# The last head group of a quantised cross-attention by token tile, its normalisation on GpSimd, and the out-projection between the last value products

**Profiler page.** The page is one execution under the profiler, slowest core; times in us unless marked ns, Lnnn a source line. Parts: engine busy times, 40 slices in busy tenths (PEclk is TensorE's granted clock), DMA queues, the critical chain, the costliest instruction groups (busy, mean ns, idle before and its releaser), DMA issues.

```text
span 1083.1 us, 16600 instructions
## 1 busy us (share of the span) xinstructions
PE 988.3 (91%) x5718; PEld 499.6 (46%) x5719; DVE 643.7 (59%) x1140; ACT 500.8 (46%) x1072; POOL 460.8 (43%) x352
## 2 busy tenths in 40 slices
PE   5999999879998888998999689999999999999993
PEld 2334444324333333343344356555556556566551
DVE  4895676599998888998899646731111111111146
ACT  2022222369999898998999732111212212212110
POOL 1043333237888787787777700072111111111165
PEclk9999999989999999999999878999999999999996
DMA  9931332588999999999787544053546645643155
GB/s 316 227 97 78 109 105 82 122 169 153 192 189 195 201 194 185 205 203 165 130 136 113 91 168 165 1 204 117 185 155 227 212 173 221 218 170 135 48 159 154
DMA packets 264496, 172.45 MB, mean 159 GB/s; under 512 B 239344, under 2 KB 239344, under 8 KB 262128
## 3 DMA queue, kind: packets, MB, share of 16 engines
q1 hardware_dynamic: 250016, 124.67, 49.3%
q0 software_dynamic: 14416, 46.94, 13.3%
HBM read 68.67 MB, written 44.63 MB: 105 GB/s over the span
## 4 chain that ended last, share of the span: by engine, by line
PE 50%; POOL 21%; DVE 13%; issue 8%; ACT 5%; DMA 2%; SPq 0%; POOLq 0%; DVEq 0%; ACTq 0%
PE ps L685 17%; POOL arena_a L1344 16%; PE ps L705 10%; PE ps L553 6%; PE ps L530 5%; PE ps L570 4%; ACT arena_a L859 3%; DVE span_max L1044 3%; POOL expert_in L1356 2%; PE ps L655 2%; PE ps L612 2%; POOL expert_in L1348 2%; PE ps L715 1%; DVE v_q L1265 1%; PE ps L696 1%
## 5 line engine op out<-in xcount | busy, mean ns | idle before, releaser
L1044 DVE TENSOR_REDUCE span_max<-ps 128x1 f32<-128x481 f32 (+2 forms) x400 | 351.4, 904 | 34.7 <-PE ps L570 28.0
L859 ACT ACTIVATE arena_a<-ps,exp_bias,q_step 128x962 uint8<-128x962 f32 (+1 forms) x288 | 329.9, 1156 | 35.0 <-PE ps L570 15.0
L1344 POOL CAST arena_a<-arena_a 128x3072 bf16<-128x3072 uint8 x100 | 274.3, 2748 | 115.6 <-DMA arena_a<-arena_a 110.2
L570 PE MATMUL ps<-arena_a,q_t 128*128 128x481 bf16 (+1 forms) x864 | 223.1, 372 | 18.6 <-DVE span_max L1044 8.9
L685 PE MATMUL ps<-arena_a,xt 128*128 x544 | 172.3, 459 | 1.7 <-issue 1.7
L1203 DVE TENSOR_TENSOR proj_d<-ps,proj_f 128x352 f32<-128x352 f32 x48 | 25.1, 524 | 205.5 <-ACT proj_f L894 205.4
L705 PE MATMUL ps<-arena_a,proj_r 128*128 (+3 forms) x288 | 134.0, 602 | 0.7 <-ACT proj_r L900 0.7
L900 ACT COPY proj_r<-ps 128x128 f32<-128x128 f32 x144 | 28.4, 270 | 227.1 <-PE ps L696 227.1
L570 PEld LDWEIGHTS ps<-arena_a,q_t 128*128 128x128 bf16 x864 | 62.2, 97 | 147.3 <-ACT arena_a L859 67.2
L685 PEld LDWEIGHTS ps<-arena_a,xt 128*128 128x128 f32 x544 | 100.5, 190 | 61.1 <-issue 17.8
L612 PE MATMUL ps<-v_q,arena_a 128*128 128x32 bf16 (+1 forms) x2400 | 80.2, 180 | 22.7 <-POOL arena_a L1344 20.7
(11 more groups left out here) (168 smaller groups left out, 958.5 us busy)
## 6 DMA issues: line engine op xcount, KB each, us to landing
arena_a<-in_w_up SPq DMA_DIRECT2D x18, 1408.0 KB, 6.4
arena_a<-in_w_down SPq DMA_DIRECT2D x18, 768.0 KB, 8.4
key_parts<-parts SPq DMA_DIRECT2D x23, 512.0 KB, 2.6
expert_in<-proj_r POOLq DMA_DIRECT2D x42, 256.0 KB, 3.6
xt<-expert_in POOLq DMA_DIRECT2D x36, 256.0 KB, 3.0
expert_out<-xt POOLq DMA_DIRECT2D x34, 256.0 KB, 2.3
arena_a<-in_ctx_t SPq DMA_DIRECT2D x3, 1536.0 KB, 13.7
expert_out<-proj_r POOLq DMA_DIRECT2D x17, 256.0 KB, 3.0
```

Source lines behind the costliest of these rows:

```text
L570: last = mm(ps[:, bank + b, 0:w], q_t[:, head, t * P:(t + 1) * P], k_t[head % NK][:, a:a + w], start=True, stop=True)
L859: nc.scalar.activation(halves[:, :, a:a + w], ps[:, bank:bank + 2, 0:w], ACT.Exp, bias=exp_bias[:, n % 2:n % 2 + 1], scale=step_of, accum_ ...
L1044: v.tensor_reduce(span_max[:, n % 2, j:j + 1], ps[:, bank:bank + len(blocks), 0:w], AX.XY, ALU.max).then_inc(s_max, 1)
L1344: p.tensor_copy(p_t[n % NPT].rearrange("p c q -> p (c q)").rearrange("p (j i) -> p j i", j=2), pt_u8[n % NT8].rearrange("p (i j) -> p j i" ...
```

**Old kernel.**

- runs: 1081.62, 1083.51, 1084.2 us; median 1083.51
- profiled execution: 1084.69 us, of which the span is 1083.1
- mean granted TensorE clock: 0.975 of full speed
- TensorE / VectorE / ScalarE / GpSimd busy: 91% / 59% / 46% / 43% of the span
- loop over attention tiles: from about 220 to 615 us
- attention's end to the logits: 614.9 to 671.9 us
- experts: from 671.9 us to the end

**Reference program.**

```python
x_n = layernorm(x)
q, k, v = heads(x_n @ Wq + bq), heads(ctx @ Wk + bk), heads(ctx @ Wv + bv)   # 16 heads of 32
q, k, v = fake_quant(q), fake_quant(k), fake_quant(v, over keys)             # steps of amax / 127
p = softmax(q @ k.T)                       # 16 heads x 800 x 2888
p = fake_quant_unsigned(p, over keys)      # steps of row max / 255
x = x + tanh(g0) * (merge_heads(p @ v) @ Wp + bp)
x_n = layernorm(x)
scores = softmax(x_n @ Wg.T)               # 16 experts in 4 groups, best 4 of the best 2 groups
x = x + tanh(g1) * (sum of 4 routed experts + shared experts)(x_n)
```

**Change tried.** The last group's tiles come in another order. Its heads 12 and 13 are taken head by head as before. Then heads 14 and 15 are taken together: tile 0 of both, tile 1 of both, the stacked tail, and tiles 2 to 5 of both (`LAST_PLACES`). So the token tiles become complete one after another, at tiles 88, 90, 93, 95, 97 and 99 of the loop, and the tails at 91.

- VectorE sums and inverts the exponential sums of a complete token tile three tiles later, inside its loop (`invert_tile`, `invert_tails`); that of the last token tile after the loop.
- GpSimd bounds the inverse and scales the token tile (`normalise`), after its cast at tiles 91, 93, 94 (tails), 96, 98 (token tiles 3 and 4) and 99 (token tile 5).
- `v_step` is multiplied into the out-projection's weights instead: GpSimd scales the four chunks of `wp_sb` in place after its casts at tiles 12 to 15. ScalarE's copies of transposed tiles become one instruction each.
- TensorE leaves its loop three tiles earlier and has the last three value products written out, with the attention transposes and the first out-projections between them. The transposes of the normed tiles go to banks 5 and 6; router products come later than before, and the last ones together.
- ScalarE's copies follow the same order.

In the diff, lines of "..." are cuts; the semaphores `s_wps`, `s_inv` and `s_low` are new.

```diff
+        LAST = (NG - 1) * GT
+        HEADWISE = (HG - 2) * (T - 1)
+        LAST_PLACES = [(NG - 1, (NG - 1) * HG + i // (T - 1), i % (T - 1)) for i in range(HEADWISE)]
+        for t in range(T - 1):
+            LAST_PLACES += [(NG - 1, H - 2, t), (NG - 1, H - 1, t)]
+            if t == 1:
+                LAST_PLACES.append((NG - 1, None, T - 1))
         def tile_place(n):
+            if n >= LAST:
+                return LAST_PLACES[n - LAST]
             g, r = divmod(n, GT)
             return (g, None, T - 1) if r == GT - 1 else (g, g * HG + r // (T - 1), r % (T - 1))
+        COMPLETE = [LAST + LAST_PLACES.index((NG - 1, H - 1, t)) for t in range(T - 1)]
+        LAST_TAIL = LAST + LAST_PLACES.index((NG - 1, None, T - 1))
+        INV_LAG = 3
+        INV_ORDER = sorted([(n, t) for t, n in enumerate(COMPLETE)] + [(LAST_TAIL, None)], key=lambda a: a[0])
...
-            def transpose_tile(src, t, done, copied, base):
+            def transpose_tile(src, t, done, copied, base, bank=0):
                 if t >= 2:
                     pe.wait_ge(copied, base + t - 1)
                 for k in range(DC):
-                    last = nc.tensor.transpose(ps[:, t % 2, k * P:(k + 1) * P],
+                    last = nc.tensor.transpose(ps[:, bank + t % 2, k * P:(k + 1) * P],
...
-            for n in range(NTILE + 4):
+            def attention_step(n):
                 if n >= 2:
...
-            for t in range(T):
+            def turn_attention(t):
                 if t < T - 1:
                     pe.wait_ge(s_attn, t + 1)
                 else:
                     pe.wait_ge(s_tout, 16 * HG)
                 transpose_tile(attn, t, s_otr, s_ot, 0)
-            pe.wait_ge(s_wp, 16)
-            for t in range(T + 3):
-                if t < T:
-                    pe.wait_ge(s_ot, t + 1)
-                    if t >= 2:
-                        pe.wait_ge(s_x1, t - 1)
-                    for k in range(DC):
-                        last = mm(ps[:, 2 + t % 2, :], attn_t[:, k, t * P:(t + 1) * P], wp_sb[:, k, :],
-                                  start=(k == 0), stop=(k == DC - 1))
-                    last.then_inc(s_out, 1)
-                if 2 <= t < T + 2:
-                    if t == 2:
-                        pe.wait_ge(s_ot, T)
-                    pe.wait_ge(s_xn, T + t - 1)
-                    transpose_tile(xn, t - 2, s_tr, s_xt, T)
-                if t >= 3:
-                    r = t - 3
-                    pe.wait_ge(s_xt, T + r + 1)
-                    for k in range(DC):
-                        last = mm(ps[:, 4, r * E:(r + 1) * E], x2_t[:, k, r * P:(r + 1) * P], wg_sb[:, k, :],
-                                  start=(k == 0), stop=(k == DC - 1))
-            last.then_inc(s_lg, 1)
+            def project_out(t):
+                pe.wait_ge(s_ot, t + 1)
+                if t >= 2:
+                    pe.wait_ge(s_x1, t - 1)
+                for k in range(DC):
+                    last = mm(ps[:, 2 + t % 2, :], attn_t[:, k, t * P:(t + 1) * P], wp_sb[:, k, :],
+                              start=(k == 0), stop=(k == DC - 1))
+                last.then_inc(s_out, 1)
+            def turn_normed(t):
+                pe.wait_ge(s_xn, T + t + 1)
+                transpose_tile(xn, t, s_tr, s_xt, T, 5)
+            def route(r):
+                pe.wait_ge(s_xt, T + r + 1)
+                for k in range(DC):
+                    last = mm(ps[:, 4, r * E:(r + 1) * E], x2_t[:, k, r * P:(r + 1) * P], wg_sb[:, k, :],
+                              start=(k == 0), stop=(k == DC - 1))
+                return last
+            for n in range(NTILE + 1):
+                attention_step(n)
+            pe.wait_ge(s_max, NM * NTILE)
+            turn_attention(0)
+            turn_attention(1)
+            weigh_values(NTILE - 3)
+            turn_attention(2)
+            pe.wait_ge(s_wps, DC)
+            project_out(0)
+            weigh_values(NTILE - 2)
+            turn_attention(3)
+            turn_attention(4)
+            pe.wait_ge(s_exp, NE * NTILE)
+            project_out(1)
+            weigh_values(NTILE - 1)
+            project_out(2)
+            turn_attention(5)
+            project_out(3)
+            turn_attention(6)
+            turn_normed(0)
+            project_out(4)
+            turn_normed(1)
+            project_out(5)
+            turn_normed(2)
+            route(0)
+            project_out(6)
+            for t in range(3, T):
+                turn_normed(t)
+                route(t - 2)
+            route(T - 2)
+            route(T - 1).then_inc(s_lg, 1)
...
+                src = ps[:, bank + t % 2, :].rearrange("p (k q) -> p k q", k=DC)
+                nc.scalar.copy(dst[:, :, t * P:(t + 1) * P], src).then_inc(copied, 1)
...
-            for n in range(NTILE - 3, NTILE):
-                keep_output(n)
-            for t in range(T):
-                copy_transposed(t, s_otr, 0, s_ot, attn_t, v_step)
-            norm(2, 2, x2_t)
+            def copy_attention(t):
+                copy_transposed(t, s_otr, 0, s_ot, attn_t)
+            copy_attention(0)
+            copy_attention(1)
+            keep_output(NTILE - 3)
+            copy_attention(2)
+            keep_output(NTILE - 2)
+            copy_attention(3)
+            copy_attention(4)
+            keep_output(NTILE - 1)
+            for t in range(T + 2):
+                if t < T:
+                    root(2, t)
+                if t < 2:
+                    copy_attention(5 + t)
+                else:
+                    copy_transposed(t - 2, s_tr, T, s_xt, x2_t, 5)
...
+            def invert(inv, sums):
+                link(v.tensor_reduce(inv, sums, AX.X, ALU.add))
+                v.reciprocal(inv, inv).then_inc(s_inv, 1)
+            def invert_tile(t):
+                dve.wait_ge(s_exp, NE * (COMPLETE[t] + 1))
+                invert(inv_sum[:, :, t], exp_sums[:, :, t, :])
+            def invert_tails():
+                dve.wait_ge(s_exp, NE * (LAST_TAIL + 1))
+                invert(tail_inv[:, :], tail_sums[:, :, :])
...
-            dve.wait_ge(s_exp, NE * NTILE)
-            for inv, sums in ((inv_sum[:, :, 0:T - 1], exp_sums[:, :, 0:T - 1, :]), (tail_inv[:, :], tail_sums[:, :, :])):
-                link(v.tensor_reduce(inv, sums, AX.X, ALU.add))
-                link(v.reciprocal(inv, inv))
-                link(v.tensor_scalar(inv, inv, 1e-8, None, ALU.max))
-            dve.wait_ge(s_ao, NTILE)
-            v.tensor_tensor(attn_tail, attn_tail, spread(tail_inv[:, :], [P, NG, HD]), ALU.mult).then_inc(s_tnorm, 1)
+                for t in range(T - 1):
+                    if n == COMPLETE[t] + INV_LAG:
+                        invert_tile(t)
+                if n == LAST_TAIL + INV_LAG:
+                    invert_tails()
             for t in range(T - 1):
-                a = attn[:, t, :].rearrange("p (h d) -> p h d", h=H)
-                v.tensor_tensor(a, a, spread(inv_sum[:, :, t], [P, H, HD]), ALU.mult).then_inc(s_attn, 1)
+                if COMPLETE[t] + INV_LAG > NTILE:
+                    invert_tile(t)
...
+            def normalise(i, done, t):
+                pool.wait_ge(s_inv, i + 1)
+                pool.wait_ge(s_ao, done + 1)
+                inv = tail_inv[:, :] if t is None else inv_sum[:, :, t]
+                p.tensor_scalar(inv, inv, 1e-8, None, ALU.max).then_inc(s_low, 1)
+                pool.wait_ge(s_low, i + 1)
+                if t is None:
+                    p.tensor_tensor(attn_tail, attn_tail, spread(inv, [P, NG, HD]), ALU.mult).then_inc(s_tnorm, 1)
+                else:
+                    a = attn[:, t, :].rearrange("p (h d) -> p h d", h=H)
+                    p.tensor_tensor(a, a, spread(inv, [P, H, HD]), ALU.mult).then_inc(s_attn, 1)
...
+                for i, (done, t) in enumerate(INV_ORDER):
+                    if n == min(done + 3, max(done, NTILE - 2)):
+                        normalise(i, done, t)
+                if n == 12:
+                    pool.wait_ge(s_wp, 16)
+                    pool.wait_ge(s_vi, NG)
+                if 12 <= n < 12 + DC:
+                    p.tensor_scalar(wp_sb[:, n - 12, :], wp_sb[:, n - 12, :], v_step[:, n - 12:n - 11], None,
+                                    ALU.mult).then_inc(s_wps, 1)
```

29 lines of the change are left out of this document (12 added, 17 removed).

**Forecast.** VectorE, ScalarE and TensorE were taken to bound the loop, then a thin chain, then TensorE. Terms: 17.1 us less on TensorE's line, 2.5 less by clock, 5.3 more in the loop: 14.3 less, 1069.2 us; range 1064 to 1077.

**Effect.** The edit saved 1.0% of the run time.

The changed kernel takes 1072.84 us, the median of five runs (1069.21 to 1074.1), against 1084.2 (1081.62 to 1085.13, five runs) for the kernel before in the same comparison: a ratio of 0.9895 with a 95% interval of [0.9871, 0.992], 11.4 us less. (In what follows every ratio is to the kernel before in the same comparison, with such an interval.) The forecast was 14.3 less and 1069.2 us. The time lies in the range (1064 to 1077) and just outside the forecast's own (1066.5 to 1072). The profiled execution of after is its fastest, 1069.21 us with a span of 1067.7; the other four took 1071.98 to 1074.1.

What follows compares the result with a forecast made beforehand.

Steps and rivals of the forecast that it cites:

- D: Attention loop over 100 tiles: the change's added work and new tile order lengthen it by 5.3 us.
- TensorE's new line: From the last exponential: last projection ends after 32.2 us, logits come at 654.8 instead of 671.89, 17.1 us less.
- (a): In the loop: the tail tile, moved from the group's end to its middle, no longer hides its cost, 2.3 us.
- (b): In VectorE's loop: five inversions at 0.45 us each, less its slack, cost 1.7 us, bounds 0 and 2.3.
- (c): On GpSimd in the loop: four normalisations delay the casts behind them, 0.7 us, bounds 0 and 5.7.
- (d): On GpSimd at tiles 12 to 15: four scalings of the out-projection's weights cost 0.6 us, bounds 0 and 4.6.
- The clock: TensorE stays at 2.4 GHz around 616 and at the end; first shared product 4.74 instead of 7.25, 2.5 us less.
- What hides: Work off the critical line: VectorE's residuals, SyncE's small DMAs and the expert weights' landing, with 12 us of cover.
- The clock at 616: Rival, chance 0.12: TensorE's clock falls there all the same, 3.4 us plus the 2.5 not won; 1073 to 1075.
- The dear loop: Rival, chance 0.14: GpSimd's normalisations and casts collide with transposing DMAs, loop pays 9 to 11 us; 1073 to 1075.
- the cheap one: Rival, chance 0.08: VectorE and GpSimd delays fall on the same tiles, loop pays 2.5 us; 1066.
- the slower side: Rival, chance 0.03: VectorE's in-loop reductions and reciprocals wait 2.3 us each for casts, loop pays 23 more; 1092.

Runs made afterwards that it cites:

- e0_control: The changed kernel run again with no edit, as the measure for the other runs; 1072.78 us, ratio 0.9874 to the kernel before.
- e2: Changed kernel with GpSimd's four weight scalings moved from tiles 12 to 15 to tiles 70 to 73; 1074.09 us, ratio 0.9895 to the kernel before.
- e11: Changed kernel with scaling in ScalarE's copies, second projection before tile 4's transpose, half of shared product 0 before tile 5's normed transposes; 1065.39 us.
- e4: Changed kernel with the last three value products put ahead of all out-projections, so no interleaving; 1083.41 us, ratio 0.9983 to the kernel before.
- e5: Changed kernel with the last group's heads taken one after another, interleaving and the tail's new place kept; 1082.44 us, ratio 0.997 to the kernel before.
- e7: Changed kernel with the first half of shared product 0 put ahead of the transposes of normed tile 5; 1072.59 us, ratio 0.9884 to the kernel before.
- e3: Changed kernel with one router product more ahead of the gap before the sixth norm, one fewer behind; 1072.12 us, ratio 0.989 to the kernel before.

**Why the prediction was nearly right.**

The direction and the mechanism held; the size was 2.9 us too good in the medians. In the profiled pair the span fell by 15.4 us, from before to the control's profile by 9.2 us. The parts, worked out from the profiles, against the forecast's terms are:

| part | forecast | measured, after | measured, e0_control |
|---|---|---|---|
| before the first value product | 0 | -2.2 | +2.5 |
| loop, D | +5.3 | +3.0 | +2.3 |
| last exponential to end of last projection | -16.9 | -16.6 | -16.6 |
| last projection to logits and first hidden transpose | -2.7 | +0.9 | +2.5 |
| experts | 0 | -0.6 | 0.0 |

Only the third line repeats to 0.1 us. That the sum of after comes so near to the forecast is in part luck: two errors of opposite sign, and a start of the loop that no edit made.

**TensorE's new line** was right nearly to the instruction: 32.5 us from the last exponential to the end of the last projection, forecast 32.2; the first projection starts 1.3 us after the last exponential, forecast 1.7. Tile 4 was ready 7.4 us after it, forecast 7.5: of the two normalisations one took 1.4 us (0.27 for the bound, 1.07 for the multiplication) and the other 1.8, its multiplication 1.49 us long while VectorE worked on the first residual, together the 3.2 forecast. TensorE's wait for tile 4 is 1.15 us, not 0.7, because TensorE itself was there about 0.5 us earlier than forecast. VectorE's residuals were never waited for, only its norm of tile 5 (0.84 us).

**D, the loop's price**, was too high by 2.3 us in this pair (3.0 in the control's; neither is surer than the scatter of the loop column, 1.7 us), and its parts were mis-sized both ways. (a) The tail's new place: 1.25 us by elimination, forecast 2.3. (b) The inversions ran in 0.20 and 0.26 us, the 0.45 forecast, but cost the loop 0.2 us in all, not 1.7. (The reason is only argued: at those tiles something else ended last.) (c) The normalisations: nothing, forecast 0.7. (d) The weight scalings: 1.57 us each and 2.4 to 2.8 us at their place, 1 to 2 over the loop, forecast 0.6. The step that failed in (d) was to value an unseen form between 0.45 and 1.16 us; it lay above both bounds. GpSimd's DMA issues of 0.58 us a tile, which stand at those tiles too, were left out of the sum as well; but in e2, where there are none, the scalings were not clearly cheaper (103.0 us against 99.9 to 101.6).

**The clock** was right for the stretch around 616 and wrong at the end. "At the end it waits under 1 us before the sixth norm, so the second fall should not come": the wait was 0.84 us, and a fall came, in every profile but e11's. In after it cost 1.96 us in the last router products (4.71 in place of 2.75) and 1.45 in the shared ones (6.19 in place of 4.74). The 2.5 us forecast became 1.06 on the shared products, and the 7.7 us to the logits became 9.8. This term is too good by 3.6 us, and D's error of 2.3 hides two thirds of it.

**What hides** stayed hidden: the expert weights, asked for from 627.93, were not waited for by the shared products at 657.93; SyncE's four small DMAs ran from 617.25 to 620.1; the 13.8 us that the logits came earlier (671.89 to 658.10) reached the end, since the part behind did not become longer.

**The signs.** Of those named, four held: the first projection within 3 us of the last exponential, two projections ahead of the last value product, no wait for residuals, and a last exponential (615.76) far from 626. The others failed: an idle piece of 1.15 us where none above 1 was to be, a clock that was not full to 680, 9.8 us to the logits instead of under 8, and scalings of 1.57 us instead of 0.7. The normalising multiplications, 1.07 to 1.49 us, lay around the 1.2.

**The rivals.** The clock at 616 did not fall (1.00 there); the other half of that rival, the 2.5 us not won at the end, came. The dear loop did not come; D, at 3.0 us, is near the cheap one. VectorE's inversions did not wait for casts (0.20 and 0.26 us each), which was the case on the slower side. And it did do something: e4 and e5 show that without either half little or nothing is left of it.

**What is not the change's.** The first value product lay between 233.6 and 238.3 us over the profiles, and the clock's falls behind the last projection were 6.8 to 13.7 us long in all kernels but e7 and e11. The profile of after was at the lucky end of both, so its 15.4 us overstate what the median shows.

**What to carry to other kernels.**

When a loop ends in a thin chain, reorder its last tiles so that units of the next stage become complete one by one, and write that stage's matmuls between the last ones of the loop: one without the other gained 1 to 3 us here, of which only e5's can be told from none, both together 11.4 and, in the control's comparison, 12.7. Work for an engine with slack cost the loop here where that engine then ended last: four scalings of 1.57 us in consecutive tiles did (2.4 to 2.8 us), normalisations spread over the last tiles did not. Fill a short wait of TensorE with matmuls that are due later anyway. In the one profile each of e7 and e11 the fall of the clock was also shorter or missing when the matmuls were 352 columns wide, and not when they were 16 wide (e3); in the times e7's gain does not show.

**What the runs showed of the hardware.**

- A multiplication on GpSimd of 128x512 f32 by one value per partition took 1.57 us, the one with two full-width operands 1.07, and a cast 2.74 us for 3072 columns.
- GpSimd and VectorE delay each other both ways: VectorE's bound of 16 columns went from 0.12 to 2.72 us and its multiplication from 0.69 to 3.16 under casts; GpSimd's multiplication went from 1.07 to 1.49 beside VectorE's residual (after). In e7, where GpSimd's multiplication began first, it kept its 1.07 us, and the second instruction of the residual took 1.41 us instead of 0.75. VectorE's reductions and reciprocals kept their 0.20 and 0.26 us under casts as without them.
- TensorE's clock fell to half at 653.8 us in after although the idle piece ahead was only 0.84 us; since the last wide projection it had had transposes and router products of 16 columns. With eight matmuls of 352 columns put among them, it fell 9.5 us after the end of the last projection instead of 5.6 and for 3.4 us (e7), or not in that stretch (e11), in one profile each.
